# A six-layer local-attention stack on one core: K and Q rows moved in 4 KB pieces, a separate tile for K's old columns, one shifted copy of x, another order

## What was changed

- K and Q: `keys` and `queries` each issue 8 DMAs of 128 KB a step (before: 16 of 64 KB), each row one piece of 4 KB. The pairing of heads changes to allow it, with the columns of V's weights and the rows of Wo reordered on the host. Each waits for both halves of the step's K (Q).
- Kb loses its 32 old columns; they get a tile Kh. The copy into Kh waits for the last step's K and for the first half of its scores only, and `keys` still waits for it. The first window's scores take two matmuls in place of one.
- V: Vs and V2 are laid out so that a row is one piece of 4 KB (the number of DMAs stays).
- x: ACT makes one shifted fp32 copy `xs`, then rounds it whole to `xh`; the remainder `xl` is one subtraction on POOL instead of two on DVE.
- `SCHEDULE` is another: the three gelus stand closer together on ACT without an Exp or Ln between them, `a_halo` and `xl` of the next step come much earlier.

```diff
-        Kb = sb("Kb", [P, HP, W + T])
+        Kb = sb("Kb", [P, HP, T])
+        Kh = sb("Kh", [P, HP, W])
+        xs = sb("xs", [P, T])
-        Vs = sb("Vs", [P, C, 2, 512])
+        Vs = sb("Vs", [P, 2, C, 512])
...
-            def keys(m, b):
-                e.wait_ge(s["khat_done"], m * 2 + b + 1)
+            def keys(m):
+                e.wait_ge(s["khat_done"], m * 2 + 2)
                 e.wait_ge(s["k_halo"], m + 1)
                 if m:
                     e.wait_ge(s["s_done"], m * C)
                 for hq in range(HQ):
                     for half in range(2):
-                        p0 = hq % 2 * DH + half * W
-                        e.dma_start(Kb[p0:p0 + W, 4 * b + hq // 2:4 * b + 4:2, W:],
-                                    Kt[hq * W:(hq + 1) * W, half, 2 * b:2 * b + 2, :]).then_inc(s["k_in"], 16)
+                        p0, j0 = hq // 2 * DH + half * W, hq % 2 * HQ
+                        e.dma_start(Kb[p0:p0 + W, j0:j0 + HQ, :],
+                                    Kt[hq * W:(hq + 1) * W, half, :, :]).then_inc(s["k_in"], 16)
-            def queries(m, b):
-                e.wait_ge(s["rot_done"], m * 8 + 4 + 2 * b + 2)
+            def queries(m):
+                e.wait_ge(s["rot_done"], m * 8 + 8)
...
-                            ins = mm(ps[w * W:(w + 1) * W, 2 + r, h * KEYS:(h + 1) * KEYS], Qb[rows, h, c0:c0 + W],
-                                     Kb[rows, h, c0:c0 + KEYS], False, True, ...)
+                            spans = [(Kb[rows, h, c0 - W:c0 + W], 0, KEYS)] if c0 else [
+                                (Kh[rows, h, :], 0, W), (Kb[rows, h, 0:W], W, KEYS)]
+                            for k, k0, k1 in spans:
+                                ins = mm(ps[w * W:(w + 1) * W, 2 + r, h * KEYS + k0:h * KEYS + k1],
+                                         Qb[rows, h, c0:c0 + W], k, False, True, ...)
...
+            def a_xs(m, _):      # ACT
+                x0 = m % G * T
+                e.wait_ge(s["xa_done"], m + 1)
+                if m:
+                    e.wait_ge(s["xl_done"], m)
+                act(xs[0:hf, :], XA[0:hf, x0 + 1:x0 + 1 + T]).then_inc(s["xs_done"], 1)
+                act(xs[hf:, :], XA[hf:, x0:x0 + T]).then_inc(s["xs_done"], 1)
             def a_xh(m, _):
-                act(xh[0:hf, m % 2, :], XA[0:hf, x0 + 1:x0 + 1 + T]).then_inc(s["xh_done"], 1)
-                act(xh[hf:, m % 2, :], XA[hf:, x0:x0 + T]).then_inc(s["xh_done"], 1)
+                act(xh[:, m % 2, :], xs[:, :]).then_inc(s["xh_done"], 1)
             def a_halo(m, _):
                 if m % G:
-                    e.wait_ge(s["s_done"], m * C)
-                    act(Kb[:, :, 0:W], Kb[:, :, T:T + W]).then_inc(s["k_halo"], 1)
+                    e.wait_ge(s["k_in"], m * 128)
+                    e.wait_ge(s["s_done"], (m - 1) * C + 1)
+                    act(Kh[:, :, :], Kb[:, :, T - W:]).then_inc(s["k_halo"], 1)
```

More of the change, by code:

```diff
@@ L54 @@
 NORM, FF = 6, 7
[L57 to L63, removed]
+SCHEDULE = """b_lnq b_rcq a_vs0 c_xs c_xb b_rq a_vs1 a_v0 c_zc a_rot0 c_zsq c_wo a_mx0 a_sqy0 a_v1 c_rs c_mu b_rqt a_x0
+    a_xs+1 b_sub0 a_y0 a_my0 c_var b_s0 a_sqx0 a_sqy1 b_sub1 c_zn c_zh a_rl b_scale0 a_sqx1 a_xh+1 a_rot1 a_halo
+    w_h0 b_exp0 a_mx1 a_x1 b_max0 w_l0 a_y1 c_wl b_s1 a_lnk a_norm0 c_zl b_scale1 a_norm1 c_h0 a_xl+1 a_x2 b_pto0
+    a_rot2 b_pt0 a_rck b_exp1 c_gelu0 a_rh a_rot3 a_sqy2 b_max1 a_sqx2 b_pto1 c_gelu1 b_att0 a_my1 b_sum0 a_y2
+    a_mx2 b_div0 c_hm0 b_pt1 c_wh a_my2 c_h1 c_gelu2 b_oto0 a_kn0 a_sqy3 a_sp0 c_hm1 w_l1 b_sum1 w_l2 w_h2 a_sqx3
+    b_oto1 a_norm2 b_ot0 a_sp1 c_h2 c_hm2 b_att1 c_down a_x3 w_h1 a_kn1 a_y3 b_wo b_ot1 b_div1 c_fin a_mx3 a_norm3
+    a_my3 b_xb""".split()
 LAG = {"w": 0, "a": 0, "b": 1, "c": 2}
@@ L214, in program @@
             qT_done vTp_done vT_done f1_done cv_done o1_done y1_done x1_done memset_done pool_set sel_done
-            tab_in w_in w1_in veca_in wo_in w2_in vecc_in whv_done whk_done whq_done wlv_done wlk_done wlq_done w1h_done w1l_done xa_done xh_done xl_done
+            tab_in w_in w1_in veca_in wo_in w2_in vecc_in whv_done whk_done whq_done wlv_done wlk_done wlq_done w1h_done w1l_done xa_done xs_done xh_done xl_done
             vproj_done vs_done v2_in v2_halo k_in q_in proj_done sq_done mul_done rot_done norm_done rc_done ln_done r_done
@@ L275, in windows @@
                     for w in range(NW):
-                        e.dma_start(V2[r * DH + W:(r + 1) * DH, m % 2, w:w + 5:4, :],
-                                    Vs[w * W:(w + 1) * W, :, r, :]).then_inc(s["v2_in"], 16)
+                        e.dma_start(V2[r * DH + W:(r + 1) * DH, m % 2, C * w:C * w + C, :],
+                                    Vs[w * W:(w + 1) * W, r, :, :]).then_inc(s["v2_in"], 16)
                     for w in range(NW - 1):
-                        e.dma_start(V2[r * DH:r * DH + W, m % 2, w + 1:w + 6:4, :],
-                                    Vs[w * W:(w + 1) * W, :, r, :]).then_inc(s["v2_in"], 16)
-                    e.dma_start(V2[r * DH:r * DH + W, m % 2, 4, :], Vs[P - W:P, 0, r, :]).then_inc(s["v2_in"], 16)
+                        e.dma_start(V2[r * DH:r * DH + W, m % 2, C * w + C:C * w + 2 * C, :],
+                                    Vs[w * W:(w + 1) * W, r, :, :]).then_inc(s["v2_in"], 16)
+                    e.dma_start(V2[r * DH:r * DH + W, m % 2, 1, :], Vs[P - W:P, r, 0, :]).then_inc(s["v2_in"], 16)
             def halo(m):
@@ L310, in queries @@
                     for half in range(2):
-                        p0 = hq % 2 * DH + half * W
-                        e.dma_start(Qb[p0:p0 + W, 4 * b + hq // 2:4 * b + 4:2, :],
-                                    Qt[hq * W:(hq + 1) * W, half, 2 * b:2 * b + 2, :]).then_inc(s["q_in"], 16)
+                        p0, j0 = hq // 2 * DH + half * W, hq % 2 * HQ
+                        e.dma_start(Qb[p0:p0 + W, j0:j0 + HQ, :],
+                                    Qt[hq * W:(hq + 1) * W, half, :, :]).then_inc(s["q_in"], 16)
             weights_a(0)
@@ L331, in _ @@
                 windows(m)
[L332 to L335, removed]
+                keys(m)
+                queries(m)
                 halo(m)
@@ L420, in a_v @@
                 if c == 0:
-                    e.wait_ge(s["xl_done"], m * 2 + 2)
+                    e.wait_ge(s["xl_done"], m + 1)
                     e.wait_ge(s["wlv_done"], m // G + 1)
@@ L499, in b_s @@
                 if c == 0:
-                    e.wait_ge(s["q_in"], n * 256 + 256)
-                    e.wait_ge(s["k_in"], n * 256 + 256)
+                    e.wait_ge(s["q_in"], n * 128 + 128)
+                    e.wait_ge(s["k_in"], n * 128 + 128)
                     e.wait_ge(s["k_halo"], n + 1)
@@ L515, in b_s @@
                             rows = slice(r * DH, (r + 1) * DH)
-                            ins = mm(ps[w * W:(w + 1) * W, 2 + r, h * KEYS:(h + 1) * KEYS], Qb[rows, h, c0:c0 + W],
-                                     Kb[rows, h, c0:c0 + KEYS], False, True, skip_group_check=True,
-                                     tile_position=(r * DH, w * W))
+                            spans = [(Kb[rows, h, c0 - W:c0 + W], 0, KEYS)] if c0 else [
+                                (Kh[rows, h, :], 0, W), (Kb[rows, h, 0:W], W, KEYS)]
+                            for k, k0, k1 in spans:
+                                ins = mm(ps[w * W:(w + 1) * W, 2 + r, h * KEYS + k0:h * KEYS + k1], Qb[rows, h, c0:c0 + W],
+                                         k, False, True, skip_group_check=True, tile_position=(r * DH, w * W))
                 ins.then_inc(s["s_done"], 1)
@@ L550, in b_att @@
                             ins = mm(ps[w * W:(w + 1) * W, 2 + r, h * DH:(h + 1) * DH], PT[rows, h, w * W:(w + 1) * W],
-                                     V2[rows, n % 2, 4 * c + w, h * DH:(h + 1) * DH], tile_position=(r * DH, w * W))
+                                     V2[rows, n % 2, C * w + c, h * DH:(h + 1) * DH], tile_position=(r * DH, w * W))
                 ins.then_inc(s["o_done"], 1)
@@ L706, in _ @@
                 e.tensor_tensor(xg, ps[:, 7, :].rearrange("p (c n) -> p c n", c=C1), xg, ALU.add).then_inc(s["x1_done"], 1)
[L708 to L715, removed]
             def multiply(m, p, half):
@@ L770, in b_rq @@
                 e.wait_ge(s["rqt_done"], n + 1)
-                rqt = ps[:, NORM, T:T + C * P].rearrange("p (c q r) -> p c q r", c=C, q=HQ)
-                e.tensor_scalar(rq[:, :, :, :], rqt[:, :, :, 0:HQ], QK_SCALE, None, ALU.mult).then_inc(s["rq_done"], 1)
+                rqt = ps[:, NORM, T:T + C * P].rearrange("p (c q r) -> p c r q", c=C, q=HQ)
+                e.tensor_scalar(rq[:, :, :, :], rqt[:, :, 0:HQ, :], QK_SCALE, None, ALU.mult).then_inc(s["rq_done"], 1)
             def heads(x):
@@ L781, in b_scale @@
                     e.wait_ge(s["pt_done"], (n - 1) * 4 + 2 * c + 2)
-                by_row = rq[:, c].rearrange("p q h -> p (q h)").rearrange("p (j r) -> p r j", r=2)
```

(40 more changed lines are left out.)

## The program it belongs to

```python
for i in range(6):                       # DEPTH
    x = attn_layer(shift_tokens(x), Wqkv[i], ...) + x
    x = ffn_layer(shift_tokens(x), ln_g[i], ...) + x

shift_tokens: the second 64 features of a token are those of the token before it
attn_layer:   q, k, v = x @ Wqkv (16 heads of 64); q, k = l2norm * scale, then rotary;
              windows of 32 queries see their own 32 keys and the 32 before (masked);
              softmax(8 q k) v, then @ Wo
ffn_layer:    layer norm, @ W1 (2 x 341) + b1, a * gelu(gate), @ W2 + b2
```

## Where the time went without the edit

| what | value |
|---|---|
| time, median of 3 runs (lowest to highest) | 2518.39 us (2517.09 to 2519.58) |
| the profiled execution's own time | 2502.59 us |
| its span in the profile | 2500.1 us |
| mean granted PE clock, share of full speed | 0.877 |
| DMA queue of SP, share of 16 engines' time | 43.6% |
| DMA packets, and of these under 2 KB | 205832, 146736 |

### Its profile

One profiled execution on the slowest core, in us unless ns is written; L12 is line 12 of the kernel. 1 busy time (PEld: TensorE's weight loads), 2 busy tenths in 40 slices (PEclk: granted clock), 3 DMA queues, 4 the chain that ended last, 5 costly groups with the idle time before them and its releaser, 6 DMA issues.

```text
span 2500.1 us, 79165 instructions
## 1 busy us (share of the span) xinstructions
PE 1863.2 (75%) x34416; PEld 1489.8 (60%) x34416; DVE 1532.2 (61%) x2226; ACT 1345.9 (54%) x2203; POOL 768.3 (31%) x564
## 2 busy tenths in 40 slices
PE   5567787778777877777787778778787777777775
PEld 4355565556566656665565666556565656656664
DVE  7655666556566666565665656666566656665653
ACT  2134555565556556554655555565555556554653
POOL 1032332433232333223333322342333233233320
PEclk9788889888988888898999889888988988898887
DMA  2254444454453454444445534544453444445332
GB/s 77 58 129 112 106 87 101 106 126 92 104 118 86 95 135 111 92 98 110 93 94 130 127 81 98 114 94 122 102 123 81 98 108 112 91 100 113 84 87 53
DMA packets 205832, 252.86 MB, mean 101 GB/s; under 512 B 42160, under 2 KB 146736, under 8 KB 204720
## 3 DMA queue, kind: packets, MB, share of 16 engines
q1 hardware_dynamic: 205488, 247.81, 43.6%
HBM read 44.23 MB, written 2.10 MB: 19 GB/s over the span
## 4 chain that ended last, share of the span: by engine, by line
SPq 38%; PE 34%; ACT 11%; issue 8%; DMA 5%; DVE 4%; POOL 1%; ACTq 0%; DVEq 0%
PE ps L353 32%; SPq L301 19%; SPq L312 18%; DMA Qtb<-Qtb 4%; ACT PT L870 3%; ACT L870 2%; ACT sq L870 2%; PE ps L523 2%; ACT R L870 2%; ACT hid L870 1%; POOL Qtb L1084 1%; DVE UV L723 1%; DVE sq L688 1%; ACT Kb L870 1%; DVE sq L695 1%
## 5 line engine op out<-in xcount | busy, mean ns | idle before, releaser
L870 ACT ACTIVATE sq<-ps 128x512 f32<-128x512 f32 (+1 forms) x400 | 232.3, 581 | 597.2 <-PE ps L353 586.0
L723 DVE SCALAR_TENSOR_TENSOR UV<-ps,veca,rope 128x512 f32<-128x512 f32 x768 | 522.6, 738 | 45.7 <-PE ps L353 37.2
L1084 POOL TENSOR_TENSOR Kt<-UV 128x512 f32<-128x512 f32 x192 | 248.1, 1313 | 476.5 <-DVE UV L723 473.1
L1084 POOL TENSOR_TENSOR Qtb<-UV 128x512 f32<-128x512 f32 x192 | 249.5, 1320 | 433.1 <-DVE UV L723 433.0
L1094 POOL TENSOR_TENSOR E<-E,mx 128x1024 f32<-128x1024 f32 x96 | 182.8, 1904 | 491.4 <-DVE mx L789 491.4
L870 ACT ACT_TABLE_LOAD x234 | 300.2, 1283 | 4.2
L783 DVE TENSOR_TENSOR E<-ps,rq 128x1024 f32<-128x1024 f32 x96 | 117.1, 1220 | 293.5 <-PE ps L353 293.5
L353 PE MATMUL ps<-mask,identb 128*128 128x512 bf16 x192 | 76.7, 491 | 270.7 <-DMA Qtb<-Qtb 269.4
L353 PE MATMUL ps<-xh,wh 128*128 128x256 f32 x768 | 258.3, 336 | 3.5 <-ACT sq L870 2.9
L802 DVE TENSOR_TENSOR On<-ps,ri 128x1024 f32<-128x1024 f32 x96 | 117.5, 1224 | 194.8 <-issue 186.1
L353 PE MATMUL ps<-sq,ind 128*32 128x256 f32 x1536 | 230.5, 431 | 8.2 <-issue 3.9
(11 more groups left out here) (130 smaller groups left out, 3829.8 us busy)
## 6 DMA issues: line engine op xcount, KB each, us to landing
V<-Vs SPq DMA_DIRECT2D x672, 128.0 KB
Kb<-Kt SPq DMA_DIRECT2D x768, 64.0 KB
Qtb<-Qtb SPq DMA_DIRECT2D x768, 64.0 KB, 2.0
rope<-in_c_rope SPq DMA_DIRECT2D x48, 512.0 KB, 5.8
raw<-in_Wqkv SPq DMA_DIRECT2D x6, 1536.0 KB, 6.8
V<-Vs SPq DMA_DIRECT2D x96, 64.0 KB
V<-V SPq DMA_DIRECT2D x96, 64.0 KB, 2.0
wo<-in_Wo SPq DMA_DIRECT2D x6, 512.0 KB, 9.4
```

The costliest lines, as they stand in the source:

```text
L723: e.scalar_tensor_tensor(UV[:, p % 2, slot, :].rearrange("p (i t) -> p i t", i=2), ps[:, half, :].rearrange("p (i t) -> p i t", i=2), veca ...
L870: return e.activation(out, in_, f, **kw)
L1084: e.tensor_tensor(dst, u, v, op).then_inc(s["rot_done"], 1)
```

## A guess before measuring

The prediction took the 48 steps to be bound by a loop through SP's K and Q issues, not by an engine. 260 + 60 - 10 = 310 us off 2518 gave 2208 us, range 2120 to 2320 us.

## Measured

New time over old: 0.8287, so faster.

The changed kernel takes 2087.05 us, the median of 4 runs (2082.48 to 2097.26), beside 2518.98 us for the kernel before. The ratio is 0.8287 with a 95% interval of 0.8252 to 0.8323: 432 us or 17% less. The forecast was 2208 us and a range of 2120 to 2320 us.

A forecast was written before the change was run, and what follows sets the result against it.

The forecast's parts named there:

- PE's wait for the last Q rows: Before the scores: half the K and Q DMAs leave 8 issues after the last rotation, saving 5.4 us a step, 260 us.
- K no longer waits for a late copy: At SP's K issues: besides halving the DMAs, the change frees K from waiting for a late copy; no separate size given.
- Gelus together: On ACT: 2 table loads a step left of 4.9, freeing 3.7 us a step and part of PE's PT wait; 60 us.
- PE's busy time held fixed at 1863 us: On PE: its own busy time of 1863 us was taken as the floor for the kernel's time.
- Costs put at 10 us: Extra matmuls of the first window, the third ACT copy of x and new waits of the new order: something like 10 us.
- The sum of 310 us: Whole kernel: 260 us from the Q wait plus 60 us from the gelus less 10 us of costs.
- The strongest counter-case: K and Q DMAs of 128 KB land 6 us later, late K holds back Q: 2530 us; chance of slower 0.03.

## Afterwards

### Why the forecast was right in its first term and too small in its sum

The main cause of the outcome: SP issues the K and Q DMAs one after the other, at 0.6 us each, and their number stood on the loop from one step to the next. The new movement of K and Q, with 16 DMAs a step where 32 were, gave 250 us in the old order (2521.7 to 2271.3 us) and 275 us in the new one (2362.3 to 2087.1 us). That the number does it is seen where each of the 16 DMAs is cut in two, of 64 KB each, and all else of the change stays: 2528.2 us, and SP's time for one issue is still 0.6 us. The second cause is the order, and in it table loads of ACT around the logarithm, two a step, which PE had to wait for; with the new movement and the old order, leaving them out gave 135 us.

- **PE's wait for the last Q rows, put at 260 us.** It fell from 269.4 to 11.8 us, by 257.6 us. With the new movement and the old order that wait was 19.4 us; with the new order and the old movement it was 296.7 us. So the mechanism and its size were right: 8 issues behind the last rotation where 16 had stood. The forecast's remark that K no longer waits for a late copy was not needed for it: with the old order SP waited for that copy for 586.9 us, and the gain of 250 us was there.
- **Gelus together, put at 60 us by "2 table loads a step of 4.9" and "a part of the 166.7 us that PE waits for PT" (the softmax's result, copied by ACT).** This term failed, in two ways. The count was short: 49 loads stand in another row of the list of groups, so there were 283 loads, 5.9 a step, and 97 are left, 2.0 a step; ACT lost 239 us of loads and not 177 us. And the part was too small: the wait for PT went from 166.7 to 21.4 us. The timeline would have told it. From the end of the squares ahead of them to the end of the PT copies ACT takes 4.5 us, of which two loads are 2.6 us, and PE waits 3.7 us until those copies are done. With those two loads gone and the old order kept, that wait fell from 160.3 to 42.8 us and the time from 2271.3 to 2136.8 us. The Trainium skill, page "ScalarE: Activation LUTs", section "Table sets: the hidden batching unit", says that Ln and Exp share a set and need one load together. With the loads placed automatically this trace differs, and it decides: one load ahead of Ln and one more ahead of Exp. With the common set loaded by hand the trace agrees, and neither has a load.
- **PE's busy time held fixed at 1863 us, and called the floor.** This step was wrong. PE is busy for 1759.1 us after, with 1536 matmuls more. The granted clock shows why: behind each of the two waits of a step PE ran at half clock while it was busy, for some 6 us behind a wait of 3.7 us for PT. So a removed wait gives more than its length. With the new order alone, which takes away the wait for PT, the same matmuls kept PE busy for 69.2 us less; with the two loads gone in the old order it was 70.0 us less; with the new movement alone, which takes away the wait for Q, 26.0 us less in spite of the 1536 matmuls. How much of this is the clock alone was tried at one place only: with the old kernel's wait for Q filled by other matmuls the time fell by 24 us. The wait for PT was not filled in any run.
- **A wait that the forecast did not name.** PE's wait for `xl`, the remainder of x, 47.0 us before, is gone. The new movement alone and the new order alone each take it away (at most 1.8 us is left).
- **Costs put at 10 us.** They were larger. PE's waits that the profile puts down to "issue" grew from 66.9 to 170.8 us, most of it inside the matmuls of the scores (30.6 to 95.5 us). They were there with the old order too (153.5 us in all), and with the old movement the matmuls of the scores had 56.7 us of them once the wait for Q was filled. So a part of them seems to have lain hidden behind that wait. What PE waits for there stays open.
- **The sum of 310 us.** PE's idle time went down by 314.5 us, near the sum, but that is luck: 60 us stood for 145.3 us, 10 us for 104 us, and nothing for 47 us. What the sum lacked against the measured 432 us is the 104 us of busy time.
- **The strongest counter-case, DMAs of 128 KB landing 6 us later.** It did not happen: from issue to landing they took 2.4 us where those of 64 KB took 2.0, and an issue took SP the same 0.6 us.

Of the 432 us, then, some 250 us need only the movement, 135 us more come with the two loads ahead of the PT copies, and about 50 us are left for the rest of the new order, two more loads a step among it: 2136.8 to 2087.1 us. The shares depend on what is there already: the same six loads a step, put back in the new order, cost 90 us. Within the movement only the number of issues was changed alone; V's longer pieces and the making of `xh` and `xl` were not.

### What to carry to other kernels

Where a queue's issues stand in the chain, count them between the producer's end and the consumer's start: here fewer and larger DMAs paid by the number, though an early half batch was given up for them. List what the other engine does just before and during a wait, instruction by instruction; a table load that stood there cost 1.5 us, more than its 1.28 us. When a wait of some us on PE goes, take the half-clock work behind it off as well, instead of holding PE's busy time fixed.

### What the runs showed of the hardware

- A DMA of 64 KB and one of 128 KB each held SP's queue for 0.59 to 0.60 us as a rule, with 0.04 us between two.
- An ACT instruction began 0.02 us after the end of the table load ahead of it (1.28 us), and the load itself 0.01 to 0.02 us after the instruction ahead of it, so that a load cost ACT hardly more than its own length.
- Cutting 16 issues a step into 32 cost 0.57 us for each one added, nearly the whole 0.64 us.
- PE idle for 2.3 us within a row of small matmuls, with no releaser in the profile, was followed by some 3 us at half clock. It had idled for 1.5 us and 0.8 us in the 8 us ahead of that, at full clock. What it waited for is open.
